# Eight token tiles of 100 in place of seven of 128, and row lists from two numbers a row

### What does this kernel compute?

```python
h = tok(x)                                     # 32 images x 25 tokens x 192
h = layernorm(h + attn0(h))                    # linear attention, per image
# top-2 of 8 experts for every token
probs = softmax(h @ Wg); top_vals, top_idx = top_k(probs, 2)
gates = (one_hot(top_idx, 8) * top_vals[..., None]).sum(-2)
y = einsum(relu(einsum(h, W1) + b1), W2) + b2
h = layernorm(h + einsum(gates, y))
h = layernorm(h + attn1(h))                    # differential attention, 12 heads
h = layernorm(h + attn2(h))                    # q, k, v with 8 gated low-rank adapters
```

### Which lines change?

A tile is now an attention group: GT = 100 tokens, TT = 8 tiles, still four pairs. Tile t of the late projections is emitted at step t + 5 of the attention loop, where it was at the step of its last group + 4. The split copies become one copy of 400 columns. In the routing, operations cover 100 partitions and eight tiles, and the row lists are found from two numbers a row instead of three: the first number carries 128 more for a token's second pick, and VectorE works out from it the row to read and the row to write.

```diff
-TT = (T + 127) // 128
-PAIRS = (TT + 1) // 2
+TT = T // GT
+PAIRS = TT // 2
 def rows(t):
-    return min(128, T - 128 * t)
+    return GT
         def spread(dst, src, j):
-            whole = 512 // N
-            cut = 512 - whole * N
-            if j == 0:
-                return [(view(dst[:, 0:1], [[32, whole], [1, N]]), view(src[:, 0:1], [[N, whole], [1, N]])),
-                        (dst[:, 32 * whole:32 * whole + cut], src[:, whole * N:512])]
...
+            return (view(dst[:, 32 * HALF_IMG * j:32 * HALF_IMG * j + 1], [[32, HALF_IMG], [1, N]]),
+                    view(src[:, 0:1], [[N, HALF_IMG], [1, N]]))
                 for t in tiles:
                     n = rows(t)
-                    at = 128 * (t % 4)
+                    at = GT * (t % 4)
             for t in range(TT):
-                half = 1 if 128 * t + rows(t) <= HALF else 2
+                half = 1 if t < 4 else 2
                 pe.wait_ge(o0_act, half)
                 pe.wait_ge(o0_dve, half)
                 project0(t)
-                mm = pe.matmul(ps[:, IDS_BANK, 0:3 * NBLK], in_row[0:n, i, :], blk_ids[0:n, i, :, :]...
+                mm = pe.matmul(ps[:, IDS_BANK, 0:2 * NBLK], in_row[0:n, i, :], blk_ids[0:n, i, :, :]...
             def project(call, t, wa, wb):
-                pe.wait_ge(o1_done, G * call + last_group(t) + 1)
+                pe.wait_ge(o1_done, G * call + t + 1)
                     for t in range(TT):
-                        if last_group(t) + 4 == step:
+                        if t + 5 == step:
                             project(call, t, wa, wb)
                 for t in range(TT):
-                    if last_group(t) + 4 > G + 2:
+                    if t + 5 > G + 2:
                         project(call, t, wa, wb)
-            dve.tensor_tensor(blk_ids[:, :, :, :], over(in_blk[:, :, :], 3), view(ids, [[3, PICKS], [0, NBLK], [1, 3]]), ALU.mult)
+            dve.tensor_tensor(blk_ids[0:GT, :, :, :], over(in_blk[0:GT, :, :], 2), view(ids[0:GT, :], [[2, PICKS], [0, NBLK], [1, 2]]), ALU.mult)
-                dve.tensor_tensor(in_row[:, part, :], over(slot_row[:, part], 128), ...
+                dve.tensor_tensor(in_row[0:GT, part, :], over(slot_row[0:GT, part], 128), ...
-            link(dve.tensor_copy(found[:, :, :], ps[:, IDS_BANK, 0:3 * NBLK].rearrange("p (b v) -> p b v", v=3)))
+            link(dve.tensor_copy(found[:, :, :], ps[:, IDS_BANK, 0:2 * NBLK].rearrange("p (b v) -> p b v", v=2)))
+            dve.tensor_scalar(second[:, :], found[:, :, 0], 128.0, -128.0, ALU.is_gt, ALU.mult)
             link(dve.scalar_tensor_tensor(from_at[:, :], found[:, :, 0], -1.0, found[:, :, 1], ALU.add, ALU.add))
-            dve.tensor_scalar(from_row[:, :], from_at[:, :], 0.0, None, ALU.max).then_inc(from_ready, 1)
-            link(dve.scalar_tensor_tensor(unused[:, :], found[:, :, 0], 0.0, spare_row, ALU.is_equal, ALU.mult))
-            link(dve.tensor_tensor(unused[:, :], unused[:, :], found[:, :, 0], ALU.add))
-            dve.scalar_tensor_tensor(to_row[:, :], unused[:, :], -1.0, found[:, :, 2], ALU.add, ALU.add).then_inc(to_ready, 1)
+            link(dve.tensor_tensor(from_sum[:, :], from_at[:, :], second[:, :], ALU.add))
+            dve.tensor_scalar(from_row[:, :], from_sum[:, :], 0.0, None, ALU.max).then_inc(from_ready, 1)
+            dve.scalar_tensor_tensor(unused[:, :], found[:, :, 0], 0.0, spare_row, ALU.is_equal, ALU.mult)
+            link(dve.scalar_tensor_tensor(to_sum[:, :], second[:, :], (128.0 - T) / 128.0, from_at[:, :], ALU.mult, ALU.add))
+            dve.tensor_tensor(to_row[:, :], unused[:, :], to_sum[:, :], ALU.add).then_inc(to_ready, 1)
```

More of the change, by code:

```diff
@@ L33 @@
 KCH = KP // 128
-TT = (T + 127) // 128
-TP = TT * 128
-PAIRS = (TT + 1) // 2
 IG = 4
@@ L70 @@
 CONSTS = [("ident", 128), ("mask1", HQ), ("iota8", E), ("wp0ta", 256), ("wp0tb", 256), ("resa", RES_A), ("resb", RES_B)]
-MOEC = [("tri", 128), ("every", 128), ("iota128", 128), ("ids", 3 * PICKS), ("thr", THR), ("before", (E + 1) * E), ("over", E),
+MOEC = [("tri", 128), ("every", 128), ("iota128", 128), ("ids", 2 * PICKS), ("thr", THR), ("before", (E + 1) * E), ("over", E),
         ("iota_blk", NBLK), ("spare_row", NBLK)]
-EXACT = 3 * 128 + 3 * PICKS
+EXACT = 3 * 128 + 2 * PICKS
 W0A = [("wkv0", KV), ("wq0", 128), ("wp0", 2 * LW), ("wg0", E)]
@@ L218, in build @@
         in_blk = sb("in_blk", [128, PICKS, NBLK], BF16, scope=ffn)
-        blk_ids = sb("blk_ids", [128, PICKS, NBLK, 3], BF16, scope=ffn)
-        found = sb("found", [128, NBLK, 3], scope=ffn)
+        blk_ids = sb("blk_ids", [128, PICKS, NBLK, 2], BF16, scope=ffn)
+        found = sb("found", [128, NBLK, 2], scope=ffn)
+        second = sb("second", [128, NBLK], scope=ffn)
+        from_sum = sb("from_sum", [128, NBLK], scope=ffn)
+        to_sum = sb("to_sum", [128, NBLK], scope=ffn)
         from_at = sb("from_at", [128, NBLK], scope=ffn)
@@ L469, in _ @@
                 n = rows(t0)
-                load(io["x_rows"][128 * t0:128 * t0 + n * (t1 - t0), :].rearrange("(t p) c -> p t c", p=n), x_tok[0:n, t0:t1, :], rows_out)
+                load(io["x_rows"][GT * t0:GT * t1, :].rearrange("(t p) c -> p t c", p=n), x_tok[0:n, t0:t1, :], rows_out)
             sp.wait_ge(proj_ready, TT)
@@ L484, in _ @@
                 for k in range(TOPK):
-                    r0 = T * k + 128 * t0
+                    r0 = T * k + GT * t0
                     load(y2[0:n, t0:t1, k, :], io["y_rows"][r0:r0 + n * (t1 - t0), :].rearrange("(t p) c -> p t c", p=n), y2_in[p])
@@ L489, in _ @@
                 sp.wait_ge(x_ready, 3 * TT + t + 1)
-                load(io["out"][128 * t:128 * t + rows(t), :], x_tok[0:rows(t), t, :], out_sent)
+                load(io["out"][GT * t:GT * t + GT, :], x_tok[0:rows(t), t, :], out_sent)
             sp.wait_ge(out_sent, 16 * TT)
@@ L667, in build @@
         PROJ_BANKS = [6, 7, 6, 7]
-        def last_group(t):
-            return (128 * t + rows(t) - 1) // GT
         @block.tensor
@@ L793, in residual @@
             def residual(t):
-                n, cols = rows(t), slice(128 * t, 128 * t + rows(t))
+                cols = slice(GT * t, GT * t + GT)
                 out = sum_out(t)
@@ L803, in project0 @@
                 for s in range(2):
-                    mm = pe.matmul(sum_out(t), view(o0[:, 256 * t + s:256 * t + s + 1], [[2, n]]), wp0[:, s, :],
+                    mm = pe.matmul(sum_out(t), view(o0[:, 2 * GT * t + s:2 * GT * t + s + 1], [[2, n]]), wp0[:, s, :],
                                    start=False, stop=(s == 1), skip_group_check=True)
@@ L862, in _ @@
             for t in range(TT - 1):
-                pe.matmul(ps[:, RANK_BANK, E * (t + 1):E * (TT + 1)].rearrange("p (t e) -> p t e", e=E), every, view(pick_mask[:, t, :], [[0, TT - t], [1, E]]),
+                pe.matmul(ps[:, RANK_BANK, E * (t + 1):E * (TT + 1)].rearrange("p (t e) -> p t e", e=E), every[0:GT, :], view(pick_mask[0:GT, t, :], [[0, TT - t], [1, E]]),
                           start=(t == 0), stop=False, skip_group_check=True)
[L865 to L868, removed]
+            pe.matmul(ps[:, RANK_BANK, 0:E * TT], tri[0:GT, :], pick_mask[0:GT, 0:TT, :], start=False, stop=False, skip_group_check=True)
+            pe.matmul(ps[:, RANK_BANK, E * TT:E * (TT + 1)], every[0:GT, :], pick_mask[0:GT, TT - 1, :], start=False, stop=True, skip_group_check=True).then_inc(ranks_ready, 1)
             keep_busy(1, 6, 384)
@@ L874, in _ @@
                 n = rows(i % TT)
-                mm = pe.matmul(ps[:, IDS_BANK, 0:3 * NBLK], in_row[0:n, i, :], blk_ids[0:n, i, :, :].rearrange("p b v -> p (b v)"), start=(i == 0), stop=(i == PICKS - 1))
+                mm = pe.matmul(ps[:, IDS_BANK, 0:2 * NBLK], in_row[0:n, i, :], blk_ids[0:n, i, :, :].rearrange("p b v -> p (b v)"), start=(i == 0), stop=(i == PICKS - 1))
             mm.then_inc(ids_ready, 1)
@@ L983, in project @@
             def project(call, t, wa, wb):
-                pe.wait_ge(o1_done, G * call + last_group(t) + 1)
+                pe.wait_ge(o1_done, G * call + t + 1)
                 if t >= 4 and t % 2 == 0:
                     pe.wait_ge(summed, PAIRS * (1 + call) + t // 2 - 1)
-                cols = slice(128 * t, 128 * t + rows(t))
+                cols = slice(GT * t, GT * t + GT)
                 out = ps[0:rows(t), PROJ_BANKS[t // 2], (t % 2) * C:(t % 2) * C + C]
@@ L1168, in channels_out @@
                     act.wait_ge(xT_ready, TURN[layer] * TT + (4 if j == 0 else TT))
[L1169 to L1172, removed]
+                    copy(*spread(xpa, ps[:, first + j, :], j)).then_inc(xa_done, 1)
             for k in range(KCH):
@@ L1279, in _, with gate_exp @@
                 normalized(p)
-            def gate_exp(n, tiles):
+            def gate_exp(n, parts, tiles):
                 act.wait_ge(shift_ready, n + 1)
-                act.activation(gate_w[:, 2, 0:tiles], gate_w[:, 1, 0:tiles], ACT.Exp).then_inc(gexp_ready, 1)
-            gate_exp(0, TT)
```

(66 more changed lines are left out.)

4 lines of the change are left out of this document (removed).

### What did one profiled run look like?

How to read it: one execution, slowest core, us unless ns; L and a number is a source line. 1 busy time by engine, 2 the same in 40 slices (tenths; PEclk the granted TensorE clock), 3 DMA queues, 4 the chain that set the end, 5 groups by cost and what they waited for, 6 DMA issues and landing times.

```text
span 291.8 us, 6597 instructions
## 1 busy us (share of the span) xinstructions
PE 261.7 (90%) x2563; PEld 217.4 (75%) x2563; DVE 161.6 (55%) x486; ACT 122.2 (42%) x350; POOL 120.0 (41%) x189
## 2 busy tenths in 40 slices
PE   8979989979999999999999689977879799999990
PEld 8957679537999999999997368855658566767780
DVE  4886977882332321332300767578796565384874
ACT  5768774422334442334440035784232202772420
POOL 8770211216645567764423128335623100163411
PEclk9999999979999999999999999999999999999997
DMA  7999950242599999995001500000000000000002
GB/s 265 380 422 422 249 235 2 91 169 83 176 325 345 336 331 354 326 290 200 29 27 46 153 0 0 2 2 2 2 4 2 0 1 0 2 2 0 2 6 80
DMA packets 10113, 39.15 MB, mean 134 GB/s; under 512 B 1594, under 2 KB 5434, under 8 KB 7291
## 3 DMA queue, kind: packets, MB, share of 16 engines
q1 hardware_dynamic: 8163, 34.81, 32.9%
q0 software_dynamic: 1920, 3.93, 4.7%
HBM read 35.54 MB, written 3.19 MB: 133 GB/s over the span
## 4 chain that ended last, share of the span: by engine, by line
PE 68%; DVE 18%; issue 5%; ACT 4%; DMA 2%; POOL 1%; SPq 0%; POOLq 0%; DVEq 0%
PE ps L919 13%; PE ps L897 10%; PE ps L907 5%; PE ps L945 5%; PE ps L979 4%; PE ps L680 3%; PE ps L1093 3%; PE ps L956 2%; DVE st L1796 2%; DVE s L1797 2%; PE ps L966 2%; PE ps L804 2%; PE ps L990 1%; PE ps L704 1%; DVE stats L1598 1%
## 5 line engine op out<-in xcount | busy, mean ns | idle before, releaser
L631 POOL COPY v_bd<-v_f 32x192 f32<-32x192 f32 x64 | 22.5, 351 | 34.3 <-ACT v_f L1163 30.5
L1292 ACT ACTIVATE hid<-ps,w1t 128x128 f32<-128x128 f32 x72 | 19.9, 376 | 34.8 <-PE ps L908 31.2
L680 PE MATMUL ps<-w1a,consts 128*128 128x384 f32 x84 | 31.6, 517 | 1.3 <-DVE h_tok L1587 1.3
L577 POOL DMA_INDIRECT y_rows<-ys,to_row x20 | 19.8, 988 | 25.6 <-DVE ys L1748 23.2
L571 POOL DMA_INDIRECT xs<-x_rows,from_row x20 | 19.6, 981 | 22.1 <-PE ps L885 11.0
L1735 DVE COPY xga<-ps 128x128 f32<-128x128 f32 x20 | 5.8, 292 | 40.2 <-PE ps L885 39.9
L547 POOL TENSOR_TENSOR rstd<-veps,neg_half 128x2 f32<-128x2 f32 (+1 forms) x16 | 10.7, 669 | 42.0 <-DVE veps L1605 41.8
L919 PE MATMUL ps<-w1t,hid 128*128 128x192 f32 x144 | 24.6, 326 | 0.0
L680 PEld LDWEIGHTS ps<-w1a,consts 128*128 128x128 f32 x84 | 16.0, 200 | 11.3 <-issue 2.2
L919 PEld LDWEIGHTS ps<-w1t,hid 128*128 128x128 f32 x144 | 23.3, 190 | 0.0
L1796 DVE TENSOR_REDUCE st<-ps 128x24 f32<-128x600 f32 (+2 forms) x24 | 11.2, 466 | 18.4 <-PE ps L956 18.3
(11 more groups left out here) (300 smaller groups left out, 665.6 us busy)
## 6 DMA issues: line engine op xcount, KB each, us to landing
w1t<-in_wt SPq DMA_DIRECT2D x12, 1256.0 KB, 9.8
w1t_mid<-in_wt SPq DMA_DIRECT2D x3, 1256.0 KB, 11.4
w1t_top<-in_wt SPq DMA_DIRECT2D x3, 1256.0 KB, 10.1
pat<-in_pat SPq DMA_DIRECT2D x6, 496.0 KB, 6.0
w1t_low<-in_wt SPq DMA_DIRECT2D x2, 1256.0 KB, 6.3
w1a<-in_w1a SPq DMA_DIRECT2D x1, 1322.0 KB
y<-y_rows SPq DMA_DIRECT2D x6, 192.0 KB, 3.5
w1b<-in_w1b SPq DMA_DIRECT2D x1, 835.2 KB
```

The source lines that it names most:

```text
L577: pool.indirect_dma_start(io["y_rows"], bass.IndirectOffsetOnAxis(to_row[:, j:j + 1], 0), ys[:, b, :], None).then_inc(scattered[b], 16)
L631: pool.tensor_copy(dst, src).then_inc(v_placed, 1)
L680: pe.matmul(ps[:, bank, 0:width], ident, w1a[:, 0:width] if width > 128 else ident, start=True, stop=True)
L1292: ins = act.activation(hid[:, j % 2, 128 * k:128 * k + 128], hidden_out(j, k), ACT.Relu, bias=weights(j)[:, B1_AT + k:B1_AT + k + 1])
```

### How long did it take before?

| | |
|---|---|
| time, median of three runs | 295.45 us |
| span of the profiled execution | 291.8 us |
| TensorE products busy | 261.7 us, 90% |
| VectorE busy | 161.6 us, 55% |
| ScalarE busy | 122.2 us, 42% |
| GpSimd busy | 120.0 us, 41% |
| chain that ended last | PE 68%, DVE 18%, issue 5%, ACT 4%, DMA 2% |
| mean granted TensorE clock | 0.987 |

### Faster or slower?

The kernel now needs 0.95% more time.

The kernel with eight tiles takes 297.96 us, the median of 20 runs (296.59 to 299.89), against 295.36 us for the kernel before (20 runs). The ratio is 1.0095, with a 95% interval of 1.0074 to 1.0117: slower by about 1%, and within 2%. The profiled execution took 298.47 us and its span is 296.4 us.

The account below looks back on a forecast made before the run. TensorE was taken to bound the kernel (261.7 of 291.8 us busy), the change acting mostly at hand-overs between engines. Terms 1.8 + 0.5 + 0.75 + 1.0 - 0.6 gave +3.4 us: 298.8 us, range 296.3 to 301.0.

Parts of the forecast that it names:

- Instructions are paid by columns, not by tokens: Eighth tile: most instructions are paid by columns, so it costs nearly as much as a full tile.
- The first gather starts 1.8 us later: Routing ahead of the experts: all added work and small terms together start the gather about 1.8 us later.
- +0.75 us and +0.35 us for one more residual product: Routing: 28 projection passes in 5.32 us become 32, +0.75 us; one more residual product, about +0.35 us.
- The added tile's statistics (+0.35): Routing, ahead of the ranks: VectorE's last pair gets a second tile's statistics, +0.35 us.
- The two more operations ahead of the gather: Routing: two small operations in sequence ahead of the first gather, 0.18 us each plus the handover, +0.4 us.
- the list rows balanced nearly as forecast: Routing: two row-list rows grow from 896 to 1,024 columns, +0.25 us, which the narrower block list gives back.
- One more projection, +0.5 us in the first attention: First attention's last steps: one more output projection falls where TensorE is on the chain, +0.5 us.
- One more projection, +0.75 us in the second: Second attention's last steps: one more output projection falls where TensorE is on the chain, +0.75 us.
- The last norm +1.0 us: After the second attention: the last pair, 2.2 us for one 32-token tile, lengthens with two tiles, about +1.0 us.
- The copies give back some 0.6 us: Transpositions: without two-piece copies and odd edges each saves perhaps 0.2 us, some 0.6 us in all.
- The end of the expert stage gains on loads what it loses on a fourth tile: End of the expert stage: smaller loads gain what a fourth tile loses, so no net change.
- A lower clock into the first expert blocks: TensorE's longer idle time in routing lowers its clock there, about 302 us; strongest way to over 2% slower (chance 0.18).

### Why was the prediction right, and which of its terms were not?

The prediction was 298.8 us, some 1.2% slower and within 2%; measured were 297.96 us and a ratio of 1.0095. The main cause is as forecast: the eighth tile costs nearly as much as a full tile where VectorE hands tiles on one after the other. At the same mean granted clock the changed kernel's span is 1.9 us longer (295.4 against 293.5 us). Up to the end of the last norm, with its one fall of the clock (1.34 us) taken off, it is 2.2 us behind the kernel before. With the eighth tile's VectorE work and its projections left out together, 1.3 us of these went, and executions at a mean clock of 0.984 had spans of 293.8 to 293.9 us. The median of that run, 296.69 us, and its ratio, 1.0074 (1.0035 to 1.0114), are not clear of the changed kernel's by themselves; the distances carry the cause. The other part of the difference goes with a lower mean clock, median 0.9825 over the changed kernel's executions against 0.987 to 0.988 over those of the kernel before. It was not in the sum, and its cause stays open.

In the items below the first attention is attn1, the first behind the experts, the second is attn2, and attn0 is the linear attention ahead of the routing.

- *Instructions are paid by columns, not by tokens.* This held. A tile's statistics took 0.35 us with 32 tokens, and two tiles took 0.62 us with 100 tokens and 0.63 with 128. The Trainium skill says in "VectorE: DVE Perf Modes", section "Why `tensor_reduce` can't reduce along partition axis", that each of the 128 partition lanes is an independent pipeline; these rows agree.
- *The first gather starts 1.8 us later.* It started 1.16 us later. The step that failed is the projection: +0.75 us and +0.35 us for one more residual product were put in whole, but the picks started only 0.40 us later. The residual products took 0.17 us more (from attn0's last product by the queries to the first projection 2.64 us instead of 2.47), and the projection passes 0.50 more (5.82 instead of 5.32). Of these 0.67 us, 0.27 fell into slack: in the kernel before VectorE's statistics held the picks back until 51.70 us, and TensorE's projection was done at 51.39 us. The added tile's statistics (+0.35) held: from the start of the picks to the ranks' first operation are 4.06 us instead of 3.60, and leaving that work out brought back 0.33. The two more operations ahead of the gather took +0.27 instead of +0.4, and the list rows balanced nearly as forecast (+0.27 and -0.21); with three numbers a row in place of two the gather came 0.11 us later still.
- *One more projection, +0.5 us in the first attention.* This failed, though one distance shows the number: behind the eighth group's maxima the last projection ended 0.47 us later. The kernel goes on with the logits of the next gates, and these came 21.50 us behind the same maxima where they had come 21.66. They wait for VectorE, which comes to them through the third pair's norm, and that started at 11.91 us instead of 11.99: of the three projections behind the last product it needs only the first, where it needed the second. With the eighth tile's projections cut to 8 columns the logits came only 0.16 us sooner.
- *One more projection, +0.75 us in the second.* This failed in the same way. The last pair's norm started 0.21 us sooner after the logits. The added projection does delay the last one, but the last pair waits for VectorE, and VectorE's pair before it now needs only the first of the three projections behind the last product, where it needed the second. With the eighth tile's projections cut to 8 columns the last norm began and lasted as with them.
- *The last norm +1.0 us.* Measured +1.02 us (2.21 to 3.23). Without the eighth tile's VectorE work, but for 8 columns, it took 2.61 us.
- *The copies give back some 0.6 us.* This held: from the start of ScalarE's copies to the next products are 1.05 us instead of 1.34 after the experts, and 0.95 instead of 1.25 after the first attention. About half of it is the single copy: with the copies split in two again 0.3 us were lost, and the rest goes with 400 columns in place of 512.
- *The end of the expert stage gains on loads what it loses on a fourth tile.* This failed. The first sum with the loaded rows came 0.27 us later, and the fourth tile's normalisation put the key copy after it back by 0.43 us, which made it a new link of the chain.
- *A lower clock into the first expert blocks* was named as the way to 302 us. The clock does fall there, but in both kernels: it was 0.72 from 62 to 68 us before and 0.72 in the same stretch after. It also costs nothing there: another execution of the kernel before kept 1.00 from 60 to 72 us, and from the first gather to the experts' last sum it took 91.82 us, where the one with the fall took 91.80. A fall that did cost came in the first attention, where the changed kernel's profile has 0.67 and 0.50 from 197 to 201 us, and it cost 1.34 us. TensorE was busy 0.93 us in the two microseconds ahead of it, against 0.90 in the kernel before, where the clock stayed at 1.00. Filling the wait ahead of the fall moved it and gave nothing back (299.45 us).

So the sum of 3.4 us was too high for the work, which makes 1.9 us at the same clock. It had 0.6 us too much in the routing, 0.4 at the end of the first attention with its copies and 1.0 in the second attention. It left out 0.3 us that the end of the span gave back, and put at nothing the 0.7 us that came on behind the experts. The lower clock, which it left out too, brought the time back towards it: that the measured time came within 0.9 us of the forecast is partly luck.

### What carries over to other kernels?

Count the work of a new tile at each serial hand-over by what releases the next engine, not by the engine that does the work. In the first attention the added projection ended the projections 0.47 us later, but cutting it to 8 columns brought the next step only 0.16 us forward, and in the second attention nothing, since the norm ahead of that step needs an earlier projection. A smaller tile saves nothing on instructions that are paid by columns, so here seven tiles with a short last one beat eight even ones, though the even ones saved copies. Compare two traces by distances from a point ahead of the change, and set the clock's falls apart before a cause is named. Follow a distance to the event that the kernel goes on with: a later end that nothing waits for is no cost.

### What did the runs show of the hardware?

The undisturbed distances repeat very well: two executions of the same program agree within 0.04 us over the 245 us behind attn0's last product by the queries. What differs from one execution to the next is the loading at the start (43.60 to 45.54 us to the same product) and the granted clock: in the loading (1.00 or 0.63 from 20 to 24 us), at the start of the expert blocks (0.86 or 1.00 from 60 to 72 us, at the same distances) and in the first attention, where waits of TensorE alternate with short bursts.

Three profiles of the unchanged kernel before show no fall in the first attention, no fall, and one stretch of falls worth 12.35 of 304.3 us. The Trainium skill says in "TensorE: Matmul & The Clock Gate", section "What's actually happening", that the window over which activity is judged runs freely, and that the same kernel therefore starts with a different number of slow products in each run. These profiles show falls that differ between runs of one kernel, too, but in its middle; the window itself is not seen in any of them.
